# Fold of the cross-attention weights moved behind the self-attention, eight part buffers, first keys and half of the border on Pool's queue

### Which function is being tuned?

```python
x = x + self_attention(_layernorm(x), Wq, Wk, Wv, Wo, pek, pev)   # (2, 1024, 256), 16 heads of 16, causal
#   scores = Q K^T / 4 + (Q . pek[clip(key - query, -256, 256) + 256]) / 4
#   out    = softmax(scores) V + softmax(scores) . pev[the same index]
x = x + cross_attention(_layernorm(x), ctx_768, Wq, Wk, Wv, Wo, bo)  # context (2, 77, 192), 16 heads of 64
x = x + mixture(_layernorm(x), wg, W, b)   # here with 8 experts of 256 tokens, the first that chose each
```

### What does the change do?

The fold moves behind the self-attention. Its units of keys, values and U are put among the last folds of the attention's output, its units of G between the groups of the output projection; G goes straight into `g_sb`, with no trip over HBM, and U still goes over `umat`. `parts` becomes a ring of eight. Position scores of step 0 are spread over groups 2 and 3 of the front. SyncE loads the queries of steps 0 to 2 itself. The border is stored in two halves by Pool, the second after the first keys. The tables of positions are prepared inside group 0, the token tiles are loaded first, and all of SBUF is laid out anew. The zero tile `zb` goes. Loads for the output projection no longer wait for the last attention output.

```diff
-Q_SLOTS = (0, 0, 1, 1, 0, 2)
-K_SLOTS = (0, 1, 0, 1, 2, 0)
+Q_SLOTS = (0, 0, 0, 1, 1, 2)
+K_SLOTS = (0, 1, 2, 0, 1, 0)
+PARTS = 8
...
-        def units_at(g, j):
-            if g == 0:
-                return range(0)
-            at = 4 * (g - 1) + j
-            return range(XUNITS * at // SLOTS, XUNITS * (at + 1) // SLOTS)
+        def g_units(g):
+            return range(XU + g * PER_GROUP, XU + (g + 1) * PER_GROUP)
...
+        REL_AT = {(2, 2): (0, 1), (2, 3): (2, 3), (3, 0): (4, 5), (3, 1): (6, 7)}
...
         @block.sync
-            for dst, src in ((xk_w, xwk), (xv_w, xwv), (ctx_sb, ctxT)):
-                sp.dma_start(dst[:, :, :], src.rearrange("(c p) n -> p c n", p=CTXC)).then_inc(s_xkv, 16)
-            sp.dma_start(xq_w[:, :, :], xwqT.rearrange("(c p) n -> p c n", p=P)).then_inc(s_xq, 16)
-            sp.dma_start(xo_w[:, :, :], xwo.rearrange("(c p) n -> p c n", p=P)).then_inc(s_xo, 16)
...
-                for n in units_at(g, j):
-                    if n >= XKV:
-                        sp.wait_ge(s_xwc[n % 2], n // 2 + 1)
-                        sp.dma_start(*unit_store(n)).then_inc(s_gu[staged_at(n)[0]], 16)
...
-            for g in range(GROUPS - 1):
-                for j in range(4):
-                    store_parts(g, j)
-            for c in range(QUADS):
-                write_rel(0, c)
-            store_parts(GROUPS - 1, 0)
-            sp.wait_ge(s_pad, 32)
-            for c in range(QUADS):
-                read_bias(0, c)
-            for j in range(1, 4):
-                store_parts(GROUPS - 1, j)
+            for u in range(2, 8):
+                store_parts(u)
+            for u in (0, 1, 4, 5):
+                sp.wait_ge(s_parts[u], 16)
+            load_q(sp, 0)
+            store_parts(8)
+            store_parts(9)
+            load_q(sp, 1)
+            store_parts(10)
+            write_rel(0, 0)
+            store_parts(11)
+            write_rel(0, 1)
+            store_parts(12)
+            write_rel(0, 2)
+            sp.wait_ge(s_pad[0], 32)
+            read_bias(0, 0)
+            store_parts(13)
+            write_rel(0, 3)
+            for c in range(1, QUADS):
+                read_bias(0, c)
+            load_q(sp, 2)
+            for u in range(14, 16):
+                store_parts(u)
+            sp.wait_ge(s_pad[1], 16)
...
-            sp.wait_ge(s_on, TILES + 1)
+            sp.wait_ge(s_s, LAST * HEADS)
...
+            sp.wait_ge(s_min, LAST * HEADS + 1)
+            sp.dma_start(xo_w, xwo.rearrange("(c p) n -> p c n", p=P)).then_inc(s_xo, 16)
             sp.dma_start(wo_sb[:, :, :], woT.rearrange("(c p) n -> p c n", p=P)).then_inc(s_wo, 16)
             sp.dma_start(bo[:, :], xbo.broadcast_to([P, D])).then_inc(s_wo, 16)
-            sp.dma_start(g_sb[:, :, :, :], gmat.ap()).then_inc(s_g, 16)
+            sp.wait_ge(s_rv, 4 * LAST + 4)
+            for g in range(GROUPS):
+                sp.dma_start(xr[:, GT * g:GT * (g + 1), :], x_v[g]).then_inc(s_xr[g], 16)
+                if g == 1:
+                    sp.dma_start(xq_w, xwqT.rearrange("(c p) n -> p c n", p=P)).then_inc(s_xq, 16)
             for b in range(BATCH):
+                for n in range(XKV + STAGED * b, XKV + STAGED * (b + 1)):
+                    sp.wait_ge(s_xwc[n % 2], n // 2 + 1)
+                    sp.dma_start(*unit_store(n)).then_inc(s_gu[staged_at(n)[0]], 16)
+                for k in range(STAGED):
+                    sp.wait_ge(s_gu[k], 16 * (b + 1))
                 sp.dma_start(u_sb[:, b, 0:whole, :], ...
...
         @block.gpsimd
-            pool.dma_start(bass.AP(tensor=rel, offset=P + REL, ap=[[ROW, P], [P * ROW, 2 * HEADS], [1, 2 * P]]), ...
+            pad_half(0)
...
-            load_q(0)
-            load_q(1)
-            for k in range(2, 4):
-                pool.wait_ge(s_parts[k], 16 * 2)
-            load_k(0, 0, len(K_SLOTS))
+            for u in (2, 3, 6, 7):
+                pool.wait_ge(s_parts[u], 16)
+            load_k(pool, 0)
+            pad_half(1)
...
         @block.tensor
-                    for n in units_at(g, j):
-                        fold_unit(n)
+                    for pair in REL_AT.get((g, j), ()):
+                        rel_scores(0, pair)
...
+            for n in range(XKV):
+                fold_unit(n)
             fold_values(LAST - 1)
             for half_c in range(2):
                 values(LAST, QUADS - 1, half_c)
+            for n in range(XKV, XKV + 2):
+                fold_unit(n)
             turn_back(LAST - 1)
+            for n in range(XKV + 2, XKV + 4):
+                fold_unit(n)
             for g in range(4):
                 rel_values(LAST, g)
+                fold_unit(XKV + 4 + g)
             fold_values(LAST)
+            for n in range(XKV + 8, XKV + 10):
+                fold_unit(n)
             turn_back(LAST)
+            for n in range(XKV + 10, XU):
+                fold_unit(n)
...
             turn_o(0)
+            for n in g_units(0):
+                fold_unit(n)
             for g in range(GROUPS):
...
+                if g + 1 < GROUPS:
+                    for n in g_units(g + 1):
+                        fold_unit(n)
```

More of the change, by code:

```diff
@@ L90, in decoder_layer @@
         v_b = sb("v_b", [P, TPB, HEADS * VW], F32)
-        zb = sb("zb", [P, BANK], BF16)
+        border = sb("border", [P, 2, P], F32)
         att = ExitStack()
+        k6 = sb("k6", [STACK, HEADS, SEQ], BF16, att)
         q6 = sb("q6", [STACK, 3, HEADS, P], BF16, att)
-        k6 = sb("k6", [STACK, HEADS, SEQ], BF16, att)
+        prob = sb("prob", [P, 2 * SEQ], F32, att)
+        pvt = sb("pvt", [P, PV_BLOCKS, P * HD], F32, att)
+        picked = sb("picked", [P, HEADS, P // 2], F32, att)
+        oTs = sb("oTs", [P, BANK], F32, att)
+        early = ExitStack()
+        hT = sb("hT", [P, 2, KC, BANK], F32, early)
+        hg = sb("hg", [P, GT, D], F32, early)
+        wq_sb = sb("wq_sb", [P, KC, D], F32, early)
+        wk_sb = sb("wk_sb", [P, KC, D], F32, early)
+        wv_sb = sb("wv_sb", [P, KC, D], F32, early)
+        full = sb("full", [P, 2, BANK], F32, early)
+        rest = sb("rest", [P, 2, BANK], F32, early)
+        pk_in = sb("pk_in", [HD, REL + 1], F32, early)
+        pk_d = sb("pk_d", [HD, REL], F32, early)
+        pk_r = sb("pk_r", [HD, REL], F32, early)
+        pk_parts = sb("pk_parts", [HD, TERMS, REL], BF16, early)
+        pv_in = sb("pv_in", [P, 2, HD], F32, early)
+        pk0 = sb("pk0", [P, 1], F32, early)
+        pev0 = sb("pev0", [P, HD], F32, early)
+        st1 = sb("st1", [P, GT, 6], F32, early)
+        mv1 = sb("mv1", [P, GT, 2], F32, early)
+        rstd1 = sb("rstd1", [P, GT], F32, early)
+        sb("before_parts", [P, 280], F32, early)
+        parts = sb("parts", [P, PARTS, TERMS, BANK], BF16, early)
+        early.close()
+        bandT = sb("bandT", [P, 7, HEADS, P], F32, att)
+        pT = sb("pT", [P, 2, 4, 4, P], F32, att)
+        rel_out = sb("rel_out", [P, 2, 4, REL], F32, att)
+        bias = sb("bias", [P, HEADS, BAND], F32, att)
         p6 = sb("p6", [STACK, REL], BF16, att)
-        pvt = sb("pvt", [P, PV_BLOCKS, P * HD], F32, att)
         diag_sb = sb("diag_sb", [P, HEADS * 4], F32, att)
         fold_sb = sb("fold_sb", [P, 2, VW], F32, att)
-        rel_out = sb("rel_out", [P, 2, 4, REL], F32, att)
-        bias = sb("bias", [P, HEADS, BAND], F32, att)
         far = sb("far", [P, 2], F32, att)
@@ L119, in decoder_layer @@
[L119 to L148, removed]
         att.close()
+        turning = ExitStack()
+        kx = sb("kx", [STACK, HEADS, SEQ // 2], F32, turning)
@@ L152, in decoder_layer @@
+        turning.close()
         late = ExitStack()
-        wo_sb = sb("wo_sb", [P, KC, D], F32, late)
-        xr = sb("xr", [P, 2, GT, D], F32, late)
+        xp = sb("xp", [P, 2, XK], F32, late)
+        xpT = sb("xpT", [P, 2, XCH, P], F32, late)
+        tokrow = sb("tokrow", [P, RING, ROWW], F32, late)
+        sb("to_k6_end", [P, 80], F32, late)
+        u_sb = sb("u_sb", [P, BATCH, XCH, D], F32, late)
+        g_sb = sb("g_sb", [P, KC, BATCH, XK], F32, late)
+        sb("to_picked_end", [P, 192], F32, late)
@@ new lines, in decoder_layer @@
+        xkT = sb("xkT", [P, INNER // P, BATCH * NCTX], F32, late)
+        xvT = sb("xvT", [P, INNER // P, BATCH * NCTX], F32, late)
+        h3T = sb("h3T", [P, 2, KC * P], F32, late)
+        earlier_sb = sb("earlier_sb", [P, P], F32, late)
+        ones_sb = sb("ones_sb", [P, P], F32, late)
+        earlier_b = sb("earlier_b", [P, P], BF16, late)
+        ones_b = sb("ones_b", [P, P], BF16, late)
+        sb("to_pT_end", [P, 736], F32, late)
+        wo_sb = sb("wo_sb", [P, KC, D], F32, late)
@@ L252, in decoder_layer @@
         s_gu = [sem(f"s_gu{k}") for k in range(STAGED)]
-        s_wo, s_xr = sem("s_wo"), [sem("s_xr0"), sem("s_xr1")]
+        s_wo, s_xr = sem("s_wo"), [sem(f"s_xr{g}") for g in range(GROUPS)]
         s_att, s_add1, s_stat2, s_agg2 = sem("s_att"), sem("s_add1"), sem("s_stat2"), sem("s_agg2")
```

(148 more changed lines are left out.)

226 lines of the change are left out of this document (95 added, 131 removed).

### What did one profiled run look like?

One profiled execution on the slowest core, in us unless ns is written; L12 is line 12 of the kernel. 1 busy time (PEld: TensorE's weight loads), 2 busy tenths in 40 slices (PEclk: granted clock), 3 DMA queues, 4 the chain that ended last, 5 costly groups with the idle time before them and its releaser, 6 DMA issues.

```text
span 920.9 us, 20109 instructions
## 1 busy us (share of the span) xinstructions
PE 737.9 (80%) x7718; PEld 530.6 (58%) x7718; DVE 570.2 (62%) x1544; ACT 473.0 (51%) x1276; POOL 231.1 (25%) x340
## 2 busy tenths in 40 slices
PE   4577076887989979996898999996869999999354
PEld 2364043565666756674676667764647777777343
DVE  5334013877868668884776888873466777776231
ACT  2143033776867757774676777762025565555010
POOL 2104000231140433652334131220240022212233
PEclk9889579999999999997999999999879999999587
DMA  9836957238475696788757544321935001000231
GB/s 283 297 131 131 172 167 256 74 93 241 148 207 176 194 253 188 227 200 215 247 159 241 166 159 153 103 60 26 309 113 217 15 35 45 23 26 24 101 104 66
DMA packets 108702, 139.12 MB, mean 151 GB/s; under 512 B 8396, under 2 KB 98157, under 8 KB 107840
## 3 DMA queue, kind: packets, MB, share of 16 engines
q1 hardware_dynamic: 100208, 115.13, 39.9%
q0 software_dynamic: 8400, 22.71, 10.7%
HBM read 80.63 MB, written 59.66 MB: 152 GB/s over the span
## 4 chain that ended last, share of the span: by engine, by line
PE 52%; DVE 9%; DMA 7%; issue 6%; ACT 5%; POOL 3%; DVEq 0%; POOLq 0%; SPq 0%; ACTq 0%
PE ps L1497 10%; PE ps L1677 8%; PE ps L1643 7%; PE ps L1518 7%; PE ps L1535 6%; PE ps L1486 4%; DMA bias<-rel 3%; ACT prob L866 3%; PE ps L1383 2%; PE ps L1659 2%; PE ps L1548 2%; DMA rel<-rel_out 1%; DVE picked L1096 1%; DVE far L1070 1%; DMA xin<-slots 1%
## 5 line engine op out<-in xcount | busy, mean ns | idle before, releaser
L866 ACT ACTIVATE prob<-ps,low 128x1024 f32<-128x1024 f32 (+7 forms) x256 | 191.1, 756 | 33.1 <-DVE low L1074 32.7
L1497 PE MATMUL ps<-idf,prob 128*128 128x128 f32 x1152 | 175.4, 280 | 5.7 <-DVE pT L1086 3.7
L1497 PEld LDWEIGHTS ps<-idf,prob 128*128 128x128 f32 x1152 | 129.9, 142 | 32.3 <-issue 18.1
L880 ACT COPY bandT<-ps 128x384 f32<-128x384 f32 (+3 forms) x192 | 91.9, 478 | 98.2 <-PE ps L1497 96.8
L1486 PE MATMUL ps<-k,q 96*128 96x512 bf16 (+3 forms) x384 | 105.3, 332 | 19.0 <-ACT prob L866 16.3
L1074 DVE CUSTOM_DVE_ANT_0 ps<-ps,bias,far 128x384 f32<-128x384 f32 x160 | 100.2, 626 | 5.7
L694 POOL TENSOR_SCALAR_AFFINE_SELECT bandT<-bandT 128x512 f32<-128x512 f32 x48 | 30.6, 637 | 289.4 <-PE ps L1518 289.4
L1070 DVE TENSOR_REDUCE far<-ps 128x1 f32<-128x640 f32 (+4 forms) x160 | 88.3, 552 | 20.9 <-PE ps L1486 13.8
L931 ACT ACTIVATE xp<-ps,xlow 128x77 f32<-128x77 f32 x256 | 78.8, 360 | 31.6 <-DVE xlow L1195 31.6
L1086 DVE COPY pT<-ps 128x512 f32<-128x512 f32 (+3 forms) x132 | 72.2, 547 | 32.1 <-PE ps L1497 31.1
L816 ACT COPY rel_out<-ps 128x512 f32<-128x512 f32 (+1 forms) x128 | 72.0, 566 | 16.7 <-PE ps L1383 11.1
(11 more groups left out here) (161 smaller groups left out, 1085.9 us busy)
## 6 DMA issues: line engine op xcount, KB each, us to landing
bias<-rel SPq DMA_DIRECT2D x48, 768.0 KB, 6.0
rel<-rel_out SPq DMA_DIRECT2D x56, 512.0 KB, 4.1
q<-qparts POOLq DMA_DIRECT2D x96, 64.0 KB, 4.0
slots<-blank SPq DMA_DIRECT2D x1, 4112.0 KB, 14.1
xin<-slots SPq DMA_DIRECT2D x8, 514.0 KB, 3.3
rel<-border POOLq DMA_DIRECT2D x1, 4096.0 KB, 21.4
bias<-rel SPq DMA_DIRECT2D x8, 512.0 KB, 4.8
qparts<-parts SPq DMA_DIRECT2D x8, 384.0 KB, 7.8
```

What stands on the lines that cost most here:

```text
L866: nc.scalar.activation(probs_of(n, 0, (i + 1) * P), score(n), ACT.Exp, bias=low[:, h % 4:h % 4 + 1], scale=-1.0).then_inc(s_exp, 1)
L880: ins = nc.scalar.copy(to, ps[:, T_BANK + bank, (a - k0) * P:(z - k0) * P].rearrange("p (k n) -> p k n", n=P))
L1497: mm = pe.transpose(ps[:, T_BANK + bank, (kb - k0) * P:(kb - k0 + 1) * P], probs_of(n, kb * P, (kb + 1) * P), idf[:, :])
```

### How fast was the old version?

| | before |
|---|---|
| median of 3 runs | 929.23 us (925.25 to 933.56) |
| the profiled execution's own time | 922.61 us |
| its span | 920.9 us |
| busy, share of the span | PE 80%, PEld 58%, DVE 62%, ACT 51%, POOL 25% |
| mean granted clock of TensorE | 0.929 of full |
| PE busy and clock, 100 to 120 us | 6.66 us, 0.50 |
| PE busy and clock, 640 to 660 us | 12.39 us, 0.74 |

### Faster or slower?

Change in run time: -5.6%.

| | before | after |
|---|---|---|
| median | 927.72 us (925.25 to 933.56, 4 runs) | 877.09 us (871.96 to 880.36, 4 runs) |
| ratio of the times | | 0.9441, 95% interval 0.9371 to 0.951 |
| the profiled execution's own time | 922.61 us | 880.36 us |
| its span | 920.9 us | 878.5 us |
| PE, PEld, DVE, ACT, POOL busy | 80, 58, 62, 51, 25% | 83, 60, 64, 54, 25% |

The kernel is faster by 50.6 us at the medians. Four stretches add up to each span; the marks are the first self-attention scores, the start of the last matmul that turns softmax weights, and the first cross-attention scores.

What follows compares the result with a forecast made beforehand. The front was taken as bound by DMA traffic and the waits it puts between engines, not arithmetic. 929 - 77 (front) + 3 (bias) + 23 (fold behind) - 7 (output weights, clock) = 871 us, range 853 to 892.

Steps and rivals of the forecast that it cites:

- First scores at 84 us instead of 161.45, 77 us less: Front, ahead of the self-attention: without the fold, the first self-attention scores start near 84 us, 77 us earlier.
- TensorE through its projections near 78 us: Front: with projections and eight small relative-score products only, TensorE is done near 78 us.
- The pace of the groups: Front projections: first group through TensorE at 28.0 us, the next three some 15 to 17 us each.
- The keys were also where they were put: Front: first keys issued near 50 us, once half the key parts are stored, and landed at 75 to 85.
- SyncE stands for 15.95 us on three stores of fold results: Front of the kernel before: the fold's staging holds it, with SyncE standing 15.95 us on three stores.
- 3 us for a first step that waits for its bias: Start of the self-attention: 3 us of the gain taken back because the first step still waits for its bias.
- 23 us for the fold behind the self-attention: Behind the self-attention: the fold's some 34 us of TensorE matmuls return, putting 23 us on the path.
- The thought behind it: Behind the self-attention: bits of the returning fold fill waits of the last folds; the query fold costs perhaps 5 of 9 us.
- 7 us back from earlier output weights and a higher clock: Turning of the attention output: earlier weights remove 6.35 us of idle and its matmuls run at the higher clock, 7 us back.
- Keys, bias and border choking the DMA engines: Rival: first scores no earlier than 145 us, fold 35 us at the end, about 943 us; slower by over 1%: 0.02.

### Why was the prediction right, and where some of its steps failed?

The prediction was 871 us, between 853 and 892. It took the fold to cost far more ahead of the self-attention than behind it. Measured were 877.09 us, a ratio of 0.9441 (0.9371 to 0.951). The main cause, taking the fold of the cross-attention weights out of the front and paying for it behind the self-attention, is shown in both halves. The kernel before, with its fold left out (G and U filled by plain loads of the same size), took 861.03 us, 65.2 us less than the 926.22 us of the kernel before measured with it. The changed kernel with its fold left out took 853.28 us, 23.8 us less than with it. So the fold cost 65 us where it stood and costs 24 us where it stands now. Those two make 41 of the 51 us. The two kernels without a fold differ by 7.8 us, 861.03 against 853.28. By their profiles the tail with its earlier output weights gives 7.7, the front 4.8 (first scores at 96.74 instead of 101.54), and the self-attention and the stretch behind the tail take back 3.4 and 1.5. The last 1.5 us of the 51 is the difference between 927.72 and 926.22, the medians of the kernel before in two series.

Point by point:

- **First scores at 84 us instead of 161.45, 77 us less.** They started at 98.45, which is 63.0 us less. This is the term that was mis-sized, by 14 us, and the step that failed is the one that has TensorE through its projections near 78 us with no wait among them: they ended at 97.12. The pace of the groups was right, even a little slow: the first ended at 26.8 us, the next two took some 14.3 us each, and the fourth was begun at 56.8. The keys were also where they were put: issued from 45.83 us, with 26.7 us as the longest landing of any load of keys, they were in by 76. What was left out is that other work stands still while they land. From 50 to 58 us SyncE's queue moved nothing. SyncE stood for 27.48 us on loads of 64 KB, the position write behind them came only at 79.02, and TensorE sat idle for 25.58 us in the middle of the last group. With half of the keys' load left out, the first scores started at 87.14 us and the kernel took 863.07 us.
- **"SyncE stands for 15.95 us on three stores of fold results", read as the fold's doing.** This step was wrong as a reason. In the kernel before, the first keys were issued at 82.13 us, the stand from 91.46 falls into their landing, with 98.4% of the engines' time from 84 to 100 us on Pool's queue, and TensorE's wait of 22.34 us ended behind it:

```profile
82.13 3.33 POOL L661 DMA_DIRECT2D k<-kparts  x6
...
113.34 1.99 PE L1423 MATMUL ps<-xo_w,xvT 64*77 64x256 f32 x4 [22.34 <-DVE staged L1042]
```

```profile
q0 software_dynamic: 507, 1.87, 98.4%
```

With the fold left out of this kernel SyncE stood even longer, 30.72 us, on position writes behind the same key loads. TensorE did wait for a staging buffer of the fold, but without the fold it waited 27.13 us for a buffer of position scores. So the stand comes without the stores; they stood in it. What the fold did cost lies around the stand. With it the first keys were issued at 82.13, without it at 53.28, so 28.9 of the 59.9 us by which its first scores came earlier lie ahead of the keys; the other 31.0 us lie between the keys' issue and the first scores, where the kernel before still had fold units between all projections of the last group. How each part divides among fold loads, copies and matmuls was not tried.
- **3 us for a first step that waits for its bias.** This term was put at 3 us and is nothing that the profile shows. The first reduction, ahead of which the code waits for the bias, starts 0.69 us after the first scores in both kernels, in the changed one at

```profile
99.14 0.82 DVE L1114 TENSOR_REDUCE far<-ps 128x1 f32<-128x640 f32 x1 [0.79 <-issue]
```

The self-attention as a whole took 4.8 us more in the profiled pair, 474.0 against 469.2, but 466.3 in the changed kernel with the ring of parts back at four buffers. A difference of this size is within what that stretch varies by itself, so the runs leave open whether the change lengthened it.
- **23 us for the fold behind the self-attention.** Measured: 66.4 us of tail with it and 43.4 with it left out, 23.0 us. The thought behind it was right as well: the tail's waits hide a part of the 29.2 us of matmuls, for TensorE was busy 34.05 us in a window of 53 us before and 58.32 in one of 67 us after.
- **7 us back from earlier output weights and a higher clock.** Measured: 51.1 against 43.4 us of tail, with the fold left out of both, 7.7 us. In the full kernels the turning of the attention output went from 1.94 us after an idle stretch of 6.35 us, at a granted clock of 0.50, to 1.09 us with no idle time ahead, at 1.00, and the clock granted over the tail from 0.85 to 0.97 of full. By the Trainium skill, page "TensorE: Matmul & The Clock Gate", section "What's actually happening", an idle TensorE falls from 2.4 to 1.2 GHz; the two turnings agree with that.
- **Keys, bias and border choking the DMA engines, as the way to the other side.** It was the right danger, feared too large. The choking is real, with 25.58 us of idle TensorE, but it was in the kernel before as well, with SyncE's stand at 91.46 and TensorE's wait of 22.34 us, so it could not turn the result.

That the median came within 6 us of 871 while one term missed by 14 is luck in part. In the profiled pair the change gained 42.4 us, against 58 forecast; the medians differ by 50.6, and the runs do not say in which stretch the other 8 us lie.

The other parts of the change did little in the front: with the fold left out of both kernels, all of them together moved the first scores by 4.8 us. With the ring of parts back at four buffers the kernel took 875.57 us. With the half of the border that goes behind the keys held back until the first scores, it took 868.66 us and the first scores started 4.4 us earlier; the two intervals of the time overlap, so that gain is likely and not shown.

### What carries over to other kernels?

Work that depends on weights alone is not free at the start of a kernel. Here it cost 65 us ahead of the data's path, and in a tail full of short waits its 29.2 us of matmuls cost 23. When an engine that issues DMAs stands for long, look at what the other queues are moving at that time before you blame the transfers it stands on: take the stretch's share by queue and its GB/s. Where the engines are busy throughout at a low rate (116 GB/s here, where other stretches of the front reach 400), look for loads that write few partitions; that this is the reason for the rate was not tested by a run. Moving the keys' load behind the queries moved SyncE's stand and left the time at 875.43 us; halving it gave 863.07. The same bytes spread over more partitions were not tried.

### What was unexpected of the hardware?

- A queue can get nothing at all beside another for a while, and then an equal count of packets. From 50 to 58 us Pool's queue had 103.9% of the 16 DMA engines at 116 GB/s and SyncE's queue, with a store and loads issued, moved no packet. From 58 to 74 us the two moved 491 and 445 packets, but 1.79 and 0.44 MB, so the queue with the small packets got few bytes.
- While the key loads of 512 KB, each to 16 partitions, had the engines, the rate was 116 GB/s; with three of the six left out SyncE's stand was 12.3 us shorter. When they had ended, Pool's queue moved 1.89 MB from 74 to 80 us, 315 GB/s.
- The same matmuls of the output fold took 13.2 us in the front, where the granted clock was 0.50 from 100 to 120 us, 0.81 to 140 and 0.91 to 160, and 11.8 us in the tail at 0.97; those of keys and values together took 11.0 and 8.6 us.
